# Two feed-forward products as three products of high and low parts, set-up steps placed in the plan, loads in quarters, new step orders

**Trace summary.** The page is one execution under the profiler, slowest core; times in us unless marked ns, Lnnn a source line. Parts: engine busy times, 40 slices in busy tenths (PEclk is TensorE's granted clock), DMA queues, the critical chain, the costliest instruction groups (busy, mean ns, idle before and its releaser), DMA issues.

```text
span 1428.6 us, 49510 instructions
## 1 busy us (share of the span) xinstructions
PE 1381.6 (97%) x20683; PEld 1058.8 (74%) x20683; DVE 1066.1 (75%) x2651; ACT 957.4 (67%) x1879; POOL 549.0 (38%) x571
## 2 busy tenths in 40 slices
PE   6799999999999999999999999999999999999988
PEld 4467778687787777778777787777778677786756
DVE  7588778686786867678686786867778687786753
ACT  4367666686776767667676776757667576676756
POOL 4143625234252433535234262433535244262412
PEclk9999999999999999999999999999999999999999
DMA  4000000000000000000000000000000000000000
GB/s 151 1 17 3 17 9 4 23 3 17 9 18 8 3 24 2 17 9 3 24 3 17 9 18 9 3 25 2 17 9 2 24 17 2 9 3 9 3 8 10
DMA packets 27802, 20.07 MB, mean 14 GB/s; under 512 B 1088, under 2 KB 27200, under 8 KB 27328
## 3 DMA queue, kind: packets, MB, share of 16 engines
q1 hardware_dynamic: 27584, 16.90, 4.0%
HBM read 12.70 MB, written 4.19 MB: 12 GB/s over the span
## 4 chain that ended last, share of the span: by engine, by line
PE 90%; DVE 5%; issue 2%; ACT 2%; POOL 1%; DMA 0%; SPq 0%; DVEq 0%; ACTq 0%; POOLq 0%
PE bank L755 75%; PE bank L764 15%; DVE negmax L1337 1%; DVE negmax L1489 1%; DVE sums L1495 1%; POOL prob L1195 0%; ACT probT L1074 0%; POOL rstd L1202 0%; DVE z L1406 0%; DVE stats L1391 0%; ACT prob L1142 0%; DMA vec<-in_vectors 0%; ACT prob L1067 0%; DVE sums L1342 0%; DVE half_ctx L1356 0%
## 5 line engine op out<-in xcount | busy, mean ns | idle before, releaser
L1195 POOL TENSOR_TENSOR prob<-prob,rinv 128x512 f32<-128x512 f32 x256 | 266.8, 1063 | 276.2 <-DVE rinv L1344 276.1
L1342 DVE TENSOR_REDUCE sums<-prob 128x8 f32<-128x512 f32 x256 | 169.7, 663 | 88.6 <-ACT prob L1067 88.0
L764 PE MATMUL bank<-cst,prob 128*128 128x128 f32 x1536 | 216.8, 276 | 2.3 <-POOL prob L1222 1.1
L1222 POOL TENSOR_TENSOR prob<-prob,rinv 128x512 f32<-128x512 f32 x128 | 131.8, 1042 | 213.9 <-DVE rinv L1499 213.8
L764 PEld LDWEIGHTS bank<-cst,prob 128*128 128x128 f32 x1536 | 173.3, 141 | 44.1 <-issue 24.8
L1074 ACT ACTIVATE probT<-bank 128x512 f32<-128x512 f32 x256 | 140.1, 610 | 81.9 <-PE bank L764 46.6
L1337 DVE TENSOR_REDUCE negmax<-bank 128x8 bf16<-128x512 f32 x256 | 158.9, 675 | 35.0 <-PE bank L755 34.9
L1067 ACT ACTIVATE prob<-bank 128x512 f32<-128x512 f32 x256 | 147.5, 602 | 43.1 <-PE bank L755 41.7
L1199 POOL TENSOR_TENSOR var_eps<-mv,ln_eps 128x4 f32<-128x4 f32 x48 | 15.9, 331 | 340.6 <-DVE mv L1396 340.6
L755 PE MATMUL bank<-negmax,ident_b 128*128 128x512 bf16 x384 | 132.6, 383 | 3.5 <-DVE negmax L1337 1.9
L755 PEld LDWEIGHTS bank<-wt,Q 128*128 128x128 f32 x1024 | 121.4, 192 | 9.5 <-issue 5.3
(11 more groups left out here) (170 smaller groups left out, 3041.3 us busy)
## 6 DMA issues: line engine op xcount, KB each, us to landing
x_in<-in_x SPq DMA_DIRECT2D x16, 256.0 KB, 3.0
c_in<-in_ctx SPq DMA_DIRECT2D x16, 256.0 KB, 3.7
out<-y SPq DMA_DIRECT2D x16, 256.0 KB, 2.6
Q<-in_split_weights SPq DMA_DIRECT2D x1, 1536.0 KB, 8.5
wt<-in_weights SPq DMA_DIRECT2D x1, 1024.0 KB, 10.3
wt<-in_weights SPq DMA_DIRECT2D x1, 640.0 KB, 5.4
wt<-in_weights SPq DMA_DIRECT2D x4, 128.0 KB, 10.4
cst<-in_constants SPq DMA_DIRECT2D x1, 229.0 KB, 2.7
```

The costliest lines, as they stand in the source:

```text
L764: last = nc.tensor.transpose(o[:, k * P:(k + 1) * P], src(k), ident)
L1195: nc.gpsimd.tensor_tensor(pr, pr, ri, ALU.mult).then_inc(norm_ready.sem, 1)
L1222: nc.gpsimd.tensor_tensor(pr, pr, ri, ALU.mult).then_inc(norm3_ready.sem, 1)
L1342: nc.vector.tensor_reduce(sums[l][:, t, :], prob[l][:, t], AX.X, ALU.add).then_inc(sum_ready.sem, 1)
```

**Starting point.**

| | before |
|---|---|
| time, median of 3 runs | 1433.1 us (1430.34 to 1433.47) |
| time of the profiled execution | 1430.12 us |
| its span | 1428.6 us |
| mean granted clock | 0.997 |
| PE busy | 1381.6 us, 97% |
| PE weight loads busy (they overlap PE) | 1058.8 us, 74% |
| DVE busy | 1066.1 us, 75% |
| ACT busy | 957.4 us, 67% |
| POOL busy | 549.0 us, 38% |
| share of PE in the chain that ended last | 90% |
| transfers of x, of ctx: issue to landing, median | 3.0 us, 3.7 us |

**Computes.**

```
# layer 0: causal cross-attention (16 heads of 8), layer norm, feed-forward, layer norm
x = LN(x + (softmax(mask(q k^T / sqrt(8))) v) Wo + bo)
x = LN(x + relu(x @ W1_0 + b1) @ W2_0 + b2)          # W1_0: 128 x 512
# layer 1: cross-attention with the same context, no mask, no norm
x = x + (softmax(q k^T / sqrt(8)) v) Wo + bo
x = x + gelu(x @ W1_1 + b1) @ W2_1 + b2              # W1_1: 128 x 512
# layer 2: gated fusion with the mean of the context, layer norm
x = LN(x + gate * route * vision)
# layer 3: RMS norm of x as query, cross-attention (16 heads of 64), residual
x = x + (softmax(q k^T) v) wo
```

**Modification.**

- `W1_0` and `W1_1` move into the array of weights that are split in high and low parts. Each of the eight 128x512 products `h` of a group becomes three products of parts. ScalarE gets a step `xh` (the high part of the activations) and GpSimd a step `xl` (the low part) for each of the two layers, both with one tile `h_high` and `h_low` for all groups.
- The folding of weights (`tx`), the masks (`mk`) and the splits of weights (`wh`, `wl`) become steps of the plan. In it `q` of the first group comes between the two parts of the folding, and `mk.0` stands ahead of the first copy of xT, `mk.1` behind `c_low`. GpSimd now makes the low parts of four stretches of 1024 columns (two before), in front of its first `norm`.
- From the third group on x and ctx are loaded in four quarters each, one after the other, ctx first.
- All orders (`PLANS`) and bank assignments (`BANKS`) are new.

```diff
-for _n, _w in [("W1_0", 512), ("W2_0", 512), ("W1_1", 512), ("W2_1", 512), ("wo3", 1024)]:
+for _n, _w in [("W2_0", 512), ("W2_1", 512), ("wo3", 1024)]:
...
-SPLIT = {"Wk0": 0, "Wk1": 128, "wk3": 256, "wv3": 1280, "wq3": 2304}
+SPLIT = {"Wk0": 0, "Wk1": 128, "wk3": 256, "wv3": 1280, "wq3": 2304, "W1_0": 3328, "W1_1": 3840}
...
# the plan of the middle groups, PE and POOL, around layer 0 (old and new)
-            xT@-71.525 cT@-64.497 q.0@-62.465 k.0@-53.986 S.0.0@-50.242 shift.0.0.3@-47.318 shift.0.0.1@-47.267
...
+            xT@-78.257 cT@-72.010 q.0@-61.122 k.0@-52.070 S.0.0@-50.579 shift.0.0.1@-48.758 shift.0.0.3@-48.757
...
-            norm.0.0.1@32.652 norm.0.0.0@32.653 xb@34.265 norm.0.0.3@34.974 norm.0.0.2@35.020 norm.0.1.0@35.021
...
+            norm.0.0.0@4.200 norm.0.0.3@4.201 norm.0.0.2@7.206 norm.0.0.1@7.207 xb@13.715 norm.0.1.0@18.552
+            norm.0.1.3@19.085 norm.0.1.1@19.086 norm.0.1.2@27.094 rstd.0@29.518 xl.0@29.519 res@33.476 rstd.1@33.477
...
# the plan of the first group, starts of PE, ACT, DVE, POOL (new)
+            xT@-1900.000 cT@-1899.000 tx.0@-912.021 q.0@-909.525 tx.1@-909.031 k.0@-127.834 v.1@-111.898
...
+            wh.1@-947.154 wh.0@-947.153 c_high@-905.297 qm.0@-903.328 wh.2@-902.882 wh.4@-858.111 wh.5@-819.189
...
+            mk.0@-885.459 xT@-885.036 wl.1@-881.673 wl.0@-861.933 tx.0@-858.938 c_low@-856.060 mk.1@-856.059
...
+            xb@-950.313 wl.0@-881.352 wl.3@-881.013 wl.1@-865.068 wl.2@-860.958 norm.0.0.0@-110.777
...
             def load(tile, source, loaded, g):          # SyncE (new)
+                if g < WHOLE:
+                    rows = source[bass.ds(g * TOK, TOK), :].rearrange("(c p) f -> p c f", p=P)
+                    sp.dma_start(tile[:, :, :], rows).then_inc(loaded, 16)
+                    return
+                for k in range(CH):
+                    if k:
+                        sp.wait_ge(loaded, landed(g - 1) + 16 * k)
+                    sp.dma_start(tile[:, k, :], source[bass.ds(g * TOK + k * P, P), :]).then_inc(loaded, 16)
...
                 if g + 1 < G:
+                    sp.wait_ge(*cT_filled(g))
+                    load(c_in, ctx_in, c_loaded, g + 1)
                     sp.wait_ge(*xT_filled(g))
-                    sp.wait_ge(*cT_filled(g))
                     sp.wait_ge(*xb_ready(g))
-                    load(g + 1)
+                    load(x_in, x, x_loaded, g + 1)
...
                 elif kind == "h":                       # TensorE
                     l, j = index
                     if g == 0:
-                        pe.wait_ge(rest_loaded, REST)
-                    pe.wait_ge(*(ln_out(g, 0) if l == 0 else attout_ready(g, 1)))
-                    mm(bank(g, "h", l, j)[:, :], w(f"W1_{l}", j * P), (x1T[0] if l == 0 else x2T)[:, :])\
+                        pe.wait_ge(*low_part_ready(0, 3))
+                    pe.wait_ge(*h_low_ready(g, l))
+                    split_mm(bank(g, "h", l, j)[:, :], w_split(f"W1_{l}", j * P), (h_high[:, :], h_low[:, :]))\
                         .then_inc(h_filled.sem, 1)
...
-            for n, (kind, index, g) in enumerate(PROGRAM["PE"]):
-                if n == 2:
-                    text_weights()
+            for kind, index, g in PROGRAM["PE"]:
                 step(kind, index, g)
...
+                elif kind == "xh":                      # ScalarE
+                    l, = index
+                    if l == 0:
+                        act.wait_ge(*ln_out(g, 0))
+                        if g:
+                            act.wait_ge(*last_h(g - 1, 1))
+                    else:
+                        act.wait_ge(*attout_ready(g, 1))
+                        act.wait_ge(*last_h(g, 0))
+                    nc.scalar.activation(h_high[:, :], (x1T[0], x2T)[l][:, :], ACT.Identity).then_inc(h_high_ready.sem, 1)
...
+                elif kind == "wl":                      # GpSimd
+                    i, = index
+                    pool.wait_ge(*high_part_ready(0, i + 2))
+                    nc.gpsimd.tensor_tensor(w_low[:, PARTS[i]], staged(PARTS[i]), w_high[:, PARTS[i]], ALU.subtract)\
+                        .then_inc(low_part_ready.sem, 1)
...
+                elif kind == "xl":                      # GpSimd
+                    l, = index
+                    pool.wait_ge(*h_high_ready(g, l))
+                    nc.gpsimd.tensor_tensor(h_low[:, :], (x1T[0], x2T)[l][:, :], h_high[:, :], ALU.subtract)\
+                        .then_inc(h_low_ready.sem, 1)
...
                 elif kind == "km":                      # VectorE
...
+                    if g and l == 1:
+                        dve.wait_ge(*fused_ready(g - 1))
```

More of the change, by code:

```diff
@@ L24 @@
 NBANK = 8
+WHOLE = 2
 DUOS = GB // 2
@@ L65 @@
[L65 to L69, removed]
@@ new lines @@
+            h.1.2@86.702 h.1.3@86.703 f.1.0@91.075 f.1.1@91.118 f.1.2@91.119 f.1.3@94.361 v3.0@97.052 ag@98.578
+            gp@102.593 v3.3@103.925 k3.7@103.926 v3.4@103.927 v3.7@104.274 k3.3@105.302 v3.1@108.591 k3.4@110.254
+            lnT.2@110.255 lnF.2@112.580 q3.7@116.369 q3.0@116.387 q3.2@117.429 q3.1@117.967 q3.4@118.985 q3.6@119.086
+            q3.3@120.020 q3.5@120.021 S3.0@121.082 rows@123.675 shift3.0.1@124.012 S3.1@124.438 shift3.0.0@124.439
+            shift3.1.1@124.440 shift3.1.0@125.866 S3.2@127.984 PT3.0.1@128.897 PT3.0.0@129.084 S3.3@129.599
@@ new lines @@
+        "POOL": """
+            xb@-950.313 wl.0@-881.352 wl.3@-881.013 wl.1@-865.068 wl.2@-860.958 norm.0.0.0@-110.777
+            norm.0.0.2@-29.119 norm.0.0.1@-25.060 norm.0.0.3@-7.609 norm.0.1.0@-1.233 norm.0.1.2@9.160
+            norm.0.1.3@17.009 norm.0.1.1@32.028 rstd.0@39.174 xl.0@51.050 res@53.360 rstd.1@56.332 norm.1.0.1@64.543
+            norm.1.0.3@64.741 norm.1.0.0@65.881 norm.1.0.2@78.108 norm.1.1.1@78.156 norm.1.1.0@84.578
+            norm.1.1.2@87.014 norm.1.1.3@88.698 xl.1@102.728 rstd.2@123.579 rms@127.430 norm3.0.0@130.291
+            norm3.0.1@132.620 norm3.1.0@141.657 norm3.1.1@142.424 norm3.2.1@149.031 norm3.2.0@149.032
+            norm3.3.1@170.164 norm3.3.0@174.415""",
@@ new lines @@
+            v3.4@89.269 k3.7@90.890 f.1.3@94.193 ag@96.652 gp@100.517 v3.6@100.937 v3.5@103.537 k3.6@105.075
+            v3.3@105.077 k3.5@105.148 lnT.2@110.549 k3.4@111.640 k3.0@112.483 v3.1@113.243 v3.0@115.009 lnF.2@115.788
+            q3.5@118.537 q3.6@118.538 q3.7@118.539 q3.3@119.468 q3.4@120.195 q3.0@120.564 q3.2@121.979 q3.1@121.980
+            rows@123.496 S3.1@124.737 S3.0@124.738 shift3.0.0@125.946 shift3.0.1@126.806 shift3.1.1@126.807
+            shift3.1.0@127.005 S3.2@130.642 PT3.0.1@131.798 PT3.0.0@132.241 S3.3@136.453 O3.0@136.966 PT3.1.0@137.335
@@ new lines @@
+        "POOL": """
+            xb@-45.131 norm.0.0.1@-28.791 norm.0.0.2@-23.808 norm.0.0.0@5.357 norm.0.0.3@13.524 norm.0.1.1@22.003
+            norm.0.1.2@27.947 norm.0.1.0@32.141 norm.0.1.3@32.142 rstd.0@33.276 xl.0@33.278 res@41.281 rstd.1@41.282
+            norm.1.0.0@57.872 norm.1.0.1@60.845 norm.1.0.3@62.181 norm.1.0.2@62.564 norm.1.1.1@63.365
+            norm.1.1.3@74.130 norm.1.1.0@76.349 norm.1.1.2@82.433 xl.1@100.995 rstd.2@115.599 rms@143.361
+            norm3.0.1@143.696 norm3.0.0@145.377 norm3.1.0@146.235 norm3.1.1@149.790 norm3.2.1@158.541
+            norm3.2.0@159.300 norm3.3.0@162.066 norm3.3.1@167.919""",
@@ new lines @@
+            gp@100.748 v3.4@100.749 v3.2@101.663 k3.0@103.722 v3.6@103.723 k3.4@104.896 v3.0@104.897 k3.7@105.597
+            v3.1@105.598 k3.5@106.133 v3.5@106.257 v3.3@107.542 lnT.2@111.848 k3.3@111.850 v3.7@111.851 lnF.2@116.608
+            q3.5@118.896 q3.0@118.897 q3.4@119.368 q3.2@119.549 q3.6@119.792 q3.7@120.303 q3.1@121.461 q3.3@121.462
+            rows@123.132 S3.0@123.349 shift3.0.0@125.233 S3.1@125.234 shift3.0.1@126.217 shift3.1.0@129.191
+            shift3.1.1@129.254 S3.2@129.255 PT3.0.1@131.472 PT3.0.0@132.551 S3.3@133.540 O3.0@133.639
@@ new lines @@
+            gp@98.019 v3.3@98.572 k3.6@98.669 v3.6@98.670 k3.5@99.189 v3.4@99.909 v3.0@101.328 k3.3@101.646
+            v3.2@102.848 v3.5@106.420 v3.7@106.421 lnT.2@106.517 k3.7@106.954 v3.1@107.244 lnF.2@112.787 q3.0@114.993
+            q3.6@115.017 q3.4@115.349 q3.7@115.654 q3.2@116.211 q3.3@116.646 q3.5@116.647 q3.1@116.866 S3.0@120.034
+            rows@123.425 shift3.0.1@124.767 S3.1@124.845 shift3.0.0@125.421 S3.2@125.422 shift3.1.0@126.590
+            shift3.1.1@127.161 PT3.0.0@127.663 PT3.0.1@131.293 S3.3@134.541 O3.0@135.256 shift3.2.0@135.258
@@ new lines @@
+        "POOL": """
+            norm.0.0.1@-9.440 norm.0.0.2@-9.278 norm.0.0.0@4.557 xb@10.249 norm.0.0.3@12.697 norm.0.1.3@15.324
+            norm.0.1.1@18.235 norm.0.1.2@18.701 norm.0.1.0@19.764 rstd.0@19.765 xl.0@19.766 res@35.253 rstd.1@35.254
+            norm.1.0.3@63.212 norm.1.0.0@63.515 norm.1.0.1@69.138 norm.1.0.2@72.147 norm.1.1.1@73.292
+            norm.1.1.3@78.016 norm.1.1.2@85.959 norm.1.1.0@85.960 xl.1@98.414 rstd.2@118.078 rms@121.591
```

(166 more changed lines are left out.)

598 lines of the change are left out of this document (265 added, 333 removed).

**After the run.** The edit hardly moved the run time (+0.38%).

| | before | changed |
|---|---|---|
| time, median of 17 runs each | 1430.34 us | 1435.88 us |
| ratio of the changed kernel to the one before | | 1.0038, 95% interval 1.0029 to 1.0047 |
| span of the profiled execution | 1428.6 us | 1436.5 us |
| mean granted clock | 0.997 | 0.989 |
| PE busy | 1381.6 us | 1369.4 us |

The kernel became 5.5 us slower; 1412 us was predicted, in a range of 1404 to 1421.

What follows compares the result with a forecast made beforehand. The prediction took TensorE to bound the kernel almost everywhere. From 1433 us it took 22 for the h products, added 4 for the last group and new waits, and took 3 at the start: 1412 us, 8 in 10 between 1404 and 1421.

Steps and rivals of the forecast that it cites:

- The failed step: Amid the groups, TensorE busy 169.5 of 171.5 us: work taken from it shortens the kernel one for one, absent new waits.
- new waits there cost 1 us: Amid the groups: 1 us given back for new small waits of TensorE.
- The size of the product form: Eight h products in each of 16 groups: three products of parts take 0.17 us less than float32, 22 us in all.
- The longer path into h: High and low parts add near 1.8 us per layer; hidden between groups, 3 us given back in the last group.
- The start, 3 us gained: First q product could start some 4 us earlier; despite GpSimd's four weight splits before its first norm, 3 us gained.
- The quartered load: Loads of x: four waiting transfers, 3 us stall in each of 13 groups, 39 us, about 1451 us; slower given 0.05.

**Why the prediction was wrong.**

**The main cause.** A saving of 21 us was forecast, and the kernel became 5.5 us slower (1435.88 against 1430.34 us). The change bought its cheaper products h with a new order of all steps and new banks, and these cost nearly all that the products gain: 17 of 19 us. Five further kernels separate the two. Each ratio is to the kernel before, measured in the same set of runs (h are the eight 128x512 products of a group; "the steps for the parts" make the high and low parts of the activations, and where they are left out h reads the parts of the context instead):

| | old orders and banks | new orders and banks |
|---|---|---|
| h as float32 products | 1.0021 (1436.07 us) | 1.0101 (1447.65 us) |
| h as three products, no steps for the parts | 0.9891 (1417.48 us) | 1.0009 (1434.81 us) |
| h as three products, with the steps for the parts | 1.0420 (1494.86 us) | 1.0038 (1435.88 us), the change |

Read down, the product form gains 18.6 us in the old orders and 12.8 in the new. Read across, the new orders cost 0.80% with float32 products and 1.18% with three, 11 to 17 us. Down again, the steps that make the high and low parts cost 5.3%, 76 us, in the old orders and 0.3%, 4 us (1 to 7 by the intervals), in the new. From the kernel before to the changed one, by ratios times 1431 us: +3 us for the rest of the code (quartered loads, set-up steps as steps of the list), -19 for the products, +17 for orders and banks, +4 for the path, together +5, as measured. In the lowest row the old orders also had h, f, relu and gelu moved back by up to 1.8 us; the 76 us hold the cost of that as well, and belong to this one placement of the new steps: no other was tried.

**The failed step: work taken from TensorE amid the groups shortens the kernel one for one as long as its list finds no new wait, and new waits there cost 1 us.** The condition did not hold. The middle 12 groups are cut at one mark, a transpose of the first layer norm of group 3 and of group 15. Windows between the marks (window, its length, busy us of PE, PE loads, DVE, ACT and POOL, granted clock, DMA share, GB/s) of the kernel before, of the changed one, and of float32 products in the new orders and in the old ones:

```profile
195.36:1229.15 1033.79, 1024.61 (x15505) 789.63 (x15504) 792.44 (x1960) 715.03 (x1406) 409.51 (x420) 1.00 0.04 11
...
196.71:1230.53 1033.82, 1011.65 (x15605) 812.60 (x15604) 806.00 (x1960) 730.72 (x1428) 427.09 (x444) 1.00 0.04 12
...
195.29:1237.96 1042.67, 1022.46 (x15509) 793.40 (x15508) 806.18 (x1960) 716.47 (x1404) 395.90 (x420) 1.00 0.04 12
...
197.44:1232.76 1035.32, 1024.90 (x15505) 790.47 (x15504) 793.97 (x1960) 715.94 (x1406) 409.64 (x420) 1.00 0.04 11
```

In the changed kernel TensorE is busy 13.0 us less in these groups, as the cheaper products promised, and idle 22.2 us where it was idle 9.2: 13.0 us of new waits took back the whole saving, where 1 us had been allowed. The order brings most of them without the split: with float32 products TensorE is idle 20.2 us in the new orders and 10.4 in the old ones, and a group takes 0.6 us longer. TensorE's waits in the whole changed kernel (total, times, longest):

```profile
PE bank L779 <- issue: 13.6, 19, 1.7
PE bank L788 <- DVE z L1459: 9.0, 3, 5.0
PE bank L779 <- DVE aT L1416: 6.2, 14, 1.4
...
PE bank L788 <- POOL prob L1234: 4.2, 4, 3.2
...
PE bank L779 <- POOL h_low L1246: 2.7, 2, 2.3
```

Only 2.7 us are waits for the low part: the path is hidden. In the middle 12 groups the profile puts 4.0 us in 11 waits down to VectorE's aT and 4.0 us in 12 waits to its negmax, of which the kernel before has none there, and 9.9 us to "issue" (time in which the engine waited for nothing that the profile shows) where it was 6.9. With float32 products in the new orders there are the same 4.0 us for aT, 3.0 for negmax and 9.5 for "issue"; in the old orders there is none for aT or negmax, and 7.4 for "issue". VectorE's z, 9.0 us in three waits where it cost 4.3, is no loss of the middle: 5.0 us are in the first group (3.0 before) and 3.7 in the last (0.9 before).

**The size of the product form.** 22 us were counted from 0.17 us a product. The trace of the changed kernel has 0.70 against 0.86 us, 20 us in all, and in the old orders, without the steps for the parts, 18.6 came out. The size was nearly right. In the new orders it was 12.8; the intervals of the ratios, about 0.2% each way, are nearly as wide as that difference, and no run shows its cause.

**The longer path into h, 3 us in the last group.** For the changed kernel this was nearly right, about 4 us in all. But it was read from idle shares ("ScalarE and GpSimd have room"). Shares say nothing of distance in an in-order list: in the old orders h stood 1.5 us (layer 0) and 0.8 us (layer 1) behind its operand in the middle groups and less in the outer ones, the path is 2.5 us, not the 1.8 estimated, and the same split costs 76 us there, 47 of them in waits for the low part. The new orders avoid that price; a prediction that asked what it takes to hide the path would have looked for the cost of new orders.

**The end.** From the mark of group 15 to the end the changed kernel takes 6.6 us more (206.0 against 199.4). For the last group 3 were predicted, and not for the reason that counted: the kernels with new orders but without the steps for the parts have it too (207.9 us with float32 products, 206.4 with three, against 199.9 and 199.3 in the old orders). TensorE of the changed kernel before and after layer 2's norm of the last group:

```profile
1390.32 0.63 PE L788 MATMUL bank<-cst,x2T 128*128 128x128 f32 x4 [0.51 <-DVE x2T L1502]
...
1391.25 0.39 PE L779 MATMUL bank<-c_high,w_low 128*128 128x512 f32 x1
1395.33 1.08 PE L788 MATMUL bank<-cst,z 128*128 128x128 f32 x4 [3.69 <-DVE z L1459]
1396.07 0.78 PE L779 MATMUL bank<-c_high,w_high 128*128 128x512 f32 x1
1396.64 0.63 PE L779 MATMUL bank<-c_low,w_high 128*128 128x512 f32 x1
1397.07 0.63 PE L779 MATMUL bank<-c_high,w_low 128*128 128x512 f32 x1
```

The kernel before had more k and v products left for this place:

```profile
1384.78 0.63 PE L764 MATMUL bank<-cst,x2T 128*128 128x128 f32 x4 [1.46 <-DVE x2T L1449]
...
1388.47 0.39 PE L755 MATMUL bank<-c_high,w_low 128*128 128x512 f32 x1
1389.80 0.63 PE L764 MATMUL bank<-cst,z 128*128 128x128 f32 x4 [0.94 <-DVE z L1406]
```

From the transposes of x2T to those of z 5.0 us pass in both kernels. The kernel before has 15 products of parts for them and waits 0.94 us; the new order has three and waits 3.69. Behind the wait products start 0.43 us apart instead of 0.23: the granted clock is down to 1.2 GHz. Windows of the changed kernel around this place, columns as above:

```profile
1380.00:1393.00 13.00, 10.85 (x42) 6.92 (x41) 9.21 (x23) 5.87 (x12) 0.49 (x2) 1.00 0.07 20
1393.50:1403.00 9.50, 6.56 (x17) 4.94 (x18) 4.33 (x9) 3.12 (x12) 1.42 (x3) 0.50 0.01 3
1404.00:1430.00 26.00, 23.40 (x607) 19.55 (x606) 11.62 (x25) 19.01 (x42) 8.21 (x8) 1.00 0.01 3
```

By the Trainium skill, "TensorE: Matmul & The Clock Gate", Part 1: The HAM clock gate, an idle TensorE is put back to half its clock and regains the full one by sustained work. The trace agrees: the clock falls during the wait and is 1.00 again some 10 us later. In all, the mean clock of 0.989 stands for about 32 us at the half clock (1436.5 x 0.011 x 2) against 9 before, up to 11 us of TensorE's time, and no term of the prediction held it. It is part of what the new orders cost: without the steps for the parts the mean clock is 0.992 in the new orders and 0.995 in the old, at most 4 of the 11 to 17 us.

**The start, 3 us gained.** Nothing was: the mark of group 3 comes at 196.7 us instead of 195.4. The first q product did move forward, and GpSimd's splits of four stretches of weights, two before, stood in front of its first norm. Timeline of the changed kernel:

```profile
8.11 1.98 PE L779 MATMUL bank<-xT,wt 128*128 128x512 f32 x2
...
14.96 9.31 POOL L1227 TENSOR_TENSOR w_low<-Q,w_high 128x1024 fp32r<-128x1024 f32 x4
...
24.22 4.05 POOL L1234 TENSOR_TENSOR prob<-prob,rinv 128x512 f32<-128x512 f32 x4
25.41 1.09 PE L788 MATMUL bank<-cst,prob 128*128 128x128 f32 x4 [3.21 <-POOL prob L1234]
```

q starts at 8.11 us instead of 15.64, but GpSimd splits weights until about 24.2 us, and its first norm starts only then, 1.6 us earlier than before. TensorE waits 3.21 us for it, the clock from 25 to 85 us is 0.86, before 0.94, and the first layer norm's transposes start at 46.0 us instead of 45.5. The prediction named these splits and still counted a gain.

**The quartered load, the way to a slower kernel that the prediction named.** Four transfers of x that wait for each other, 3 us each, were to stall TensorE. That did not happen. From the third group on, in 14 groups and not the 13 counted, a quarter takes 1.8 us:

```profile
x_in<-in_x SPq DMA_DIRECT2D x56, 64.0 KB, 1.8
```

TensorE waits for x once, at the very start, for a load that is not quartered. The old orders with the quartered loads and float32 products took 1436.07 us, at most 0.33% more than the kernel before, and not 1451.

**What stays open.** The orders of the groups, those of the set-up steps and the banks were exchanged only together, so their shares are not known, nor are those of the single moves in the middle. That the waits for aT, negmax, z and "issue" are the ones that cost is read from the traces; no run took one away by itself. Where the 3 us of the rest of the new code come from was not tried.

**What to carry to other kernels.**

When a change needs a longer path into a product of the bounding engine, price two things: the path against the distance that the in-order lists leave there, not against idle shares, and the new order that hides it, which is no free term when the engine is already busy 99% of a stretch. A change that rewrites the order of everything has to be predicted with a wide range, and tried with the order alone and the product form alone. Look at the longest wait of the last group first: here a wait of 3.7 us went with 10 us at the half clock. Filling it was not tried.

**What the runs showed of the hardware that was not expected.**

- Three products of parts of 128x512 take 0.70 us where a float32 product takes 0.86, a gain of 19% for 1.5 times the instructions; products of parts start 0.23 us apart.
- GpSimd takes 1.26 us for the low part of 128x512 as fp32r, against 1.04 us for its float32 product of the same size by a broadcast factor, and 9.31 us for four of 128x1024.
- Waits of TensorE that the profile puts down to "issue", up to 1.8 us long, add up to 7.5 to 10.1 us in the four kernels with the old orders and to 12.9 to 14.8 us in the three with the new ones. In the changed kernel 10.9 of 13.6 us stand ahead of or amid the products of prob3T and V, which come in rows of 64 short matmuls (4.7 us before). With float32 products both orders have the same matmuls and 12.9 against 9.5 us, so the order, or the banks exchanged with it, matters to them; why was not tried.
